# Two interleaved recurrence chains: the second chain's double steps move from the first chain's step 52 to its step 12

## The chip, the cores and the metric

The kernel runs on one core of one Trainium2 chip. The metric is device time in microseconds (us), the median of several runs. One further execution was recorded by the profiler; every duration below comes from that one.

## What is computed

The layer normalises the input per group of channels, runs a diagonal (row) LSTM over it, and adds the result to the input. Cut to what matters:

```python
# x: [16, 128, 64, 64]; _gn: group norm over 32 groups of 4 channels
xs = skew(_gn(x))                      # row i shifted right by i: 127 columns
i_s = einsum('oi,bihw->bohw', w_is, xs) + b_is
def step(carry, ist):                  # one column (a diagonal of the image)
    h, c = carry
    h_shift = pad(h, one row down)[..., :-1]
    gates = ist + w_ss[:, :, 0] @ h_shift + w_ss[:, :, 1] @ h + b_ss
    o, f, i = sigmoid(gates[:3C]);  g = tanh(gates[3C:])
    c_new = f * c + i * g
    h_new = o * tanh(c_new)
_, hs = lax.scan(step, (h0, c0), i_s over its 127 columns)
return x + unskew(hs)
```

The scan has 127 steps, and each needs the hidden state of the step before it. Only the pixels of the diagonal that lie in the image are worked on: step t has min(t, 63) + 1 - max(0, t - 63) rows.

## The kernel before

The 16 images form two independent chains of 8 images (`CH = 2`, `B = 8`), called a (index 0) and b (index 1) here; "a13" is step 13 of chain a. The 128 channels lie on the partitions. A step of a chain has 8 columns for each row of its diagonal, so it is 8 columns wide at t = 0, 128 at t = 15, 512 at t = 63, and shrinks again to 8 at t = 126; chain a carries one column more up to t = 62 (the state of the row that comes in next, which it sets for both chains). A step is "small" (`small(t)`) up to 170 columns, which is up to t = 20 and again from t = 106 on: its four gates then share two banks of PSUM, the bias is added by a matmul (L933), and one ScalarE instruction makes three sigmoids at once (L712) after one tanh (L710). A wide step has a bank for each gate and four ScalarE instructions (L721).

Each step goes through the engines in a ring. TensorE makes the **input products** of the step (L936, 12 matmuls, three for each gate since values are split in a high and a low fp16 half, and four more for the bias in a small step), which need no hidden state, and then its **state products** (24 matmuls, L950 with the high half of h, L954 and L956 with the low half), which need `h_hi` and `h_lo` of the chain's step before. ScalarE makes the gates. VectorE multiplies (L554) and adds (L556) into the cell, ScalarE takes the tanh of the cell (L734), VectorE makes `h_hi` (L563), the full h (L572), and `h_lo` (L578). For a narrow diagonal the addition of x is made by a DMA of GpSimd (L842), for wide ones by VectorE (L589). Beside this runs the **background**: the x columns of the next block of four steps are normalised (VectorE L509 and L521 or L532, ScalarE L700) and split in two halves (ScalarE L687, VectorE L537), a share with each step; of a share, the L537 part falls into the unit that follows the step.

While chain a makes its first 12 steps alone (`LEAD = 12`), the statistics of chain b's images are still being taken on all engines. From then on the two chains take turns. The order is one list, `UNITS`, made by `plan_units()`, and every engine runs through this list in order. The planner appends one step of b ahead of each step of a; from `CATCH_UP` on it appends two, as long as b is more than one step behind. So before, b stays 12 steps behind a up to a51, gains one step with each step of a from a52 on, and is one step behind from a62 on.

`twice(u)` is true for the second step of such a double step: TensorE then makes the input products of the following step of a ahead of the state products of this one. `once_more(u)` is true for the first: VectorE then makes `h_lo` ahead of the background.

Of the kernel before, what the change touches and what calls it, by code (L numbers as in the profile page):

```python
# [26 lines left out]
HEAD = 4  # L27
LEAD = 12
MOMENTS = 11
CATCH_UP = 52  # L30
HALVES = 2
SAMPLE = 64
SCALAR_STATS = (4, 8, 10, 12, 14)
# [61 lines left out]
def plan_units():  # L95
# [3 lines left out]
    for ahead in range(LEAD, STEPS):  # L99
        for _ in range(2 if ahead >= CATCH_UP and ahead - t > 1 else 1):  # L100
            units.append((1, t))
# [950 lines left out]
```

## Time and profile before

| | us |
|---|---|
| median of 3 runs | 1142.66 (1141.87 to 1142.77) |
| the profiled execution | 1141.68 |
| its span in the trace | 1139.9 |
| TensorE busy | 1085.0 (95%) |
| VectorE busy | 935.0 (82%) |
| ScalarE busy | 734.6 (64%) |
| first alternation (a12 with b0) | about 104 us from the span's start |
| double steps (a52 to a62) | about 385 to 580 us from the span's start |

The profiled execution's time is 1.8 us more than its span (this part lies around the span) and 1.0 us below the median. The profile is read by stages: totals hide that the first 160 us and the last 30 us differ from the rest. Where a matmul's duration is listed it is some 0.17 us longer than its share of TensorE, since matmuls are pipelined; for n equal matmuls merged in one row, the spacing is the row's duration less one matmul's, over n - 1.

### The profile page before, as it was taken

To read this page: it belongs to the slowest core of one execution; us is meant where nothing else is said; L and a number is where in the kernel's file an instruction comes from. 1 tells how busy PE (TensorE), PEld (TensorE's weight loads), DVE (VectorE), ACT (ScalarE), POOL (GpSimd) and SP (SyncE) were. 2 spreads that over 40 slices of the span, in tenths; PEclk is the share of its full clock that TensorE was granted. 3 is DMA by queue.
4 is the path that set the end of the run, shared out by engine and by line. 5 is a ranking of instruction groups with operands and counts; after the bars stand their busy time and mean duration, and the time that the engine had idled before them with its cause. 6 is when DMAs were issued, how large, how long until landed. Compare 5 with 4: busy or idle time off the path is not lost.

```text
span 1139.9 us, 23453 instructions
## 1 busy us (share of the span) xinstructions
PE 1085.0 (95%) x9548; PEld 751.7 (66%) x9548; DVE 935.0 (82%) x2260; ACT 734.6 (64%) x1475; POOL 27.1 (2%) x28
## 2 busy tenths in 40 slices
PE   1598999999999999999999999999999999999997
PEld 1256889888766665555444444555566677899997
DVE  7788888888889787977877868697887877888886
ACT  2376677877766666565565656555666777788655
POOL 4000100000000000000000000000000000000011
PEclk9799999999999999999999999999999999999998
DMA  9994313222321312113013020203032022112142
GB/s 365 410 406 154 91 51 86 77 84 93 103 77 35 121 58 97 35 68 139 1 70 139 1 107 27 108 18 116 1 107 76 23 89 79 57 64 64 43 97 57
DMA packets 30203, 110.95 MB, mean 97 GB/s; under 512 B 4240, under 2 KB 7440, under 8 KB 29072
## 3 DMA queue, kind: packets, MB, share of 16 engines
q1 hardware_dynamic: 27504, 105.69, 25.4%
q0 software_dynamic: 2592, 3.77, 2.0%
q8 instruction: 74, 1.21, 0.5%
q14 instruction: 33, 0.27, 0.1%
HBM read 70.06 MB, written 35.62 MB: 93 GB/s over the span
## 4 chain that ended last, share of the span: by engine, by line
PE 80%; DVE 11%; ACT 4%; DMA 2%; issue 2%; SPq 0%; DVEq 0%; ACTq 0%
PE gate L950 35%; PE gate L936 26%; PE gate L954 9%; PE gate L956 9%; DVE stats L417 2%; DVE h_hi L563 1%; ACT cell_g L734 1%; PE gate L880 1%; DVE fio L554 1%; DVE x_lo L537 1%; DMA stage<-in_x 1%; DVE cell_g L556 1%; DVE h_lo L578 1%; DVE h_out L572 1%; DMA bias_in<-in_b_ss 1%
## 5 line engine op out<-in xcount | busy, mean ns | idle before, releaser
L950 PE MATMUL gate<-h_hi,w_t 128*128 128x16 f16 (+40 forms) x4032 | 548.5, 275 | 7.1 <-DVE h_hi L565 3.9
L721 ACT ACTIVATE fio<-gate,bias,down 128x192 f32<-128x192 f32 (+47 forms) x510 | 305.5, 633 | 222.1 <-PE gate L956 220.0
L950 PEld LDWEIGHTS gate<-h_hi,w_t 128*128 128x128 f16 x4032 | 322.0, 98 | 146.1 <-DVE h_hi L565 6.8
L936 PE MATMUL gate<-x_hi,w_t 128*128 128x8 f16 (+34 forms) x2032 | 357.4, 273 | 0.0
L936 PE MATMUL gate<-x_lo,w_t 128*128 128x8 f16 (+34 forms) x1016 | 267.2, 273 | 0.0
L554 DVE TENSOR_TENSOR fio<-fio,cell_g 128x16 f32<-128x16 f32 (+40 forms) x254 | 176.1, 693 | 103.9 <-ACT cell_g L721 91.5
L954 PE MATMUL gate<-h_lo,w_t 128*128 128x16 f16 (+40 forms) x1008 | 243.5, 275 | 2.1 <-DVE h_lo L580 1.0
L956 PE MATMUL gate<-h_lo,w_t 128*128 128x16 f16 (+40 forms) x1008 | 243.3, 275 | 0.0
L936 PEld LDWEIGHTS gate<-x_hi,w_t 128*128 128x128 f16 x2032 | 176.8, 98 | 70.5 <-issue 3.6
L563 DVE TENSOR_TENSOR h_hi<-fio,cell_g 128x8 f16<-128x8 f32 (+40 forms) x254 | 108.7, 428 | 76.0 <-ACT cell_g L734 72.1
L734 ACT ACTIVATE cell_g<-cell_g 128x8 f32<-128x8 f32 (+40 forms) x254 | 105.5, 415 | 86.4 <-DVE cell_g L556 85.3
L687 ACT CAST x_hi<-x_norm 128x384 f16<-128x384 f32 (+18 forms) x169 | 124.1, 734 | 30.4 <-DVE x_norm L532 23.1
L532 DVE TENSOR_SCALAR x_norm<-x_raw,mean,rstd 128x192 f32<-128x192 f32 (+11 forms) x312 | 134.6, 446 | 0.0
L936 PEld LDWEIGHTS gate<-x_lo,w_t 128*128 128x128 f16 x1016 | 99.5, 98 | 33.4
L537 DVE TENSOR_TENSOR x_lo<-x_norm,x_hi 128x384 f16<-128x384 f32 (+18 forms) x169 | 120.6, 714 | 0.3 <-ACT x_hi L687 0.3
L954 PEld LDWEIGHTS gate<-h_lo,w_t 128*128 128x128 f16 x1008 | 93.5, 98 | 38.5 <-DVE h_lo L580 2.4
L556 DVE TENSOR_TENSOR cell_g<-fio 128x8 f32<-128x8 f32 (+40 forms) x254 | 108.7, 428 | 8.7
L956 PEld LDWEIGHTS gate<-h_lo,w_t 128*128 128x128 f16 x1008 | 93.7, 98 | 33.5
L721 ACT ACTIVATE cell_g<-gate,bias,down 128x176 f32<-128x176 f32 (+42 forms) x170 | 108.0, 635 | 11.2 <-PE gate L956 7.2
L578 DVE TENSOR_TENSOR h_lo<-h_out,h_hi 128x8 f16<-128x8 f32 (+40 forms) x254 | 107.3, 422 | 1.8
L572 DVE TENSOR_TENSOR h_out<-fio,cell_g 128x8 f32<-128x8 f32 (+40 forms) x254 | 106.9, 421 | 0.0
L589 DVE TENSOR_TENSOR x_raw<-x_raw,h_out 128x184 f32<-128x184 f32 (+36 forms) x184 | 88.7, 482 | 0.0
(73 smaller groups left out, 458.7 us busy)
## 6 DMA issues: line engine op xcount, KB each, us to landing
stage<-in_x SPq DMA_DIRECT2D x48, 512.0 KB, 12.4
x_raw<-in_x SPq DMA_DIRECT2D x16, 512.0 KB, 14.7
x_raw<-in_x_diag SPq DMA_DIRECT2D x4, 1024.0 KB, 4.7
out_diag<-x_raw SPq DMA_DIRECT2D x4, 1024.0 KB, 4.0
x_raw<-in_x_diag SPq DMA_DIRECT2D x4, 960.0 KB, 4.6
out_diag<-x_raw SPq DMA_DIRECT2D x4, 960.0 KB, 3.7
x_raw<-in_x_diag SPq DMA_DIRECT2D x4, 896.0 KB, 4.4
out_diag<-x_raw SPq DMA_DIRECT2D x4, 896.0 KB, 3.6
```

The lines of the kernel that those rows point to most:

```text
L532: return nc.vector.tensor_scalar(dst, src, mean[:, m:m + 1], rstd[:, m:m + 1], ALU.subtract, ALU.mult)
L537: nc.vector.tensor_tensor(share_ap(x_lo[:, c, parity(k)], c, k)[:, :, :, images], share_ap(x_norm[:, c], c, k)[:, :, :, images], share_ap( ...
L554: nc.vector.tensor_tensor(both, both, cell_g[:, c, :, a:a + n], ALU.mult).then_inc(s_prod, 1)
L556: nc.vector.tensor_tensor(cell_g[:, c, 0, a:a + n], fio[:, c, 0, 0:n], fio[:, c, 1, 0:n], ALU.add).then_inc(s_c, 1)
L563: last = nc.vector.tensor_tensor(h_hi[:, c, B + a:B + a + n], o, tanh, ALU.mult)
L578: last = nc.vector.tensor_tensor(low, h, hi, ALU.subtract)
L687: nc.scalar.copy(share_ap(x_hi[:, c, parity(k)], c, k)[:, :, :, images], share_ap(x_norm[:, c], c, k)[:, :, :, images]).then_inc(s_xhi[c], 1)
L721: last = nc.scalar.activation(out, banks[c][g][:, 0:n], func, bias=bias[:, g:g + 1], scale=down[:, 0:1])
L936: last = nc.tensor.matmul(out[g][:, 0:m], w_t[:, l, g, IS, :], moving, start=not small(t) and number == 0, stop=t == 0 and number == 2, sk ...
L950: nc.tensor.matmul(out[g], w_t[:, l, g, part, :], h_hi[:, c, a + shift:a + shift + n], start=False, stop=False, skip_group_check=True)
L954: nc.tensor.matmul(out[g], w_t[:, 0, g, SHIFT, :], h_lo[:, c, a:a + n], start=False, stop=False, skip_group_check=True)
L956: return nc.tensor.matmul(out[g], w_t[:, 0, g, OWN, :], h_lo[:, c, a + B:a + B + n], start=False, stop=True, skip_group_check=True)
```

## The change

One constant differs:

```diff
-CATCH_UP = 52
+CATCH_UP = 12
```

It takes the double steps of b from a52 to a62 and puts them at a12 to a22. The list of units is then

```
before: ... a11 b0 a12 b1 a13 b2 a14 ... b39 a51 b40 b41 a52 b42 b43 a53 ... b60 b61 a62 b62 a63 b63 ...
now:    ... a11 b0 b1 a12 b2 b3 a13 ... b20 b21 a22 b22 a23 b23 a24 ... b61 a62 b62 a63 b63 ...
```

From b62 on the two lists are the same, and so are all the steps themselves: 254 units, 5250 rows of TensorE's program.

TensorE, the first places where the chains meet; gate_0 are chain a's PSUM banks, gate_1 chain b's, and the last number is the width in columns. Before:

```order
L936 MATMUL gate_1_1<-x_lo,w_t 128x8
L933 MATMUL gate_0_0<-ones,bias_t 128x105
L936 MATMUL gate_0_0<-x_hi,w_t 128x104 x2
L950 MATMUL gate_0_0<-h_hi,w_t 128x105 x4
L950 MATMUL gate_0_1<-h_hi,w_t 128x105 x12
L933 MATMUL gate_1_2<-ones,bias_t 128x16
L936 MATMUL gate_1_2<-x_hi,w_t 128x16 x2
L950 MATMUL gate_1_2<-h_hi,w_t 128x16 x4
L950 MATMUL gate_1_3<-h_hi,w_t 128x16 x12
```

And of the changed kernel:

```order
L936 MATMUL gate_1_1<-x_lo,w_t 128x8
L933 MATMUL gate_1_2<-ones,bias_t 128x16
L936 MATMUL gate_1_2<-x_hi,w_t 128x16 x2
L933 MATMUL gate_0_0<-ones,bias_t 128x105
L936 MATMUL gate_0_0<-x_hi,w_t 128x104 x2
L950 MATMUL gate_1_2<-h_hi,w_t 128x16 x4
L950 MATMUL gate_1_3<-h_hi,w_t 128x16 x12
L950 MATMUL gate_0_0<-h_hi,w_t 128x105 x4
L950 MATMUL gate_0_1<-h_hi,w_t 128x105 x12
L933 MATMUL gate_1_0<-ones,bias_t 128x24
```

The state products of b1 (16 columns) stood behind all of a12 (105 columns); now only the input products of b1 and a12 stand between b0 and them, and a12's state products come after.

VectorE at the same place, from the end of b0 on. Before:

```order
L563 TENSOR_TENSOR h_hi<-fio,cell_g 128x8
L537 TENSOR_TENSOR x_lo<-x_norm,x_hi 128x80x3
L521 TENSOR_TENSOR x_norm<-x_norm,rstd 128x32x4
L554 TENSOR_TENSOR fio<-fio,cell_g 128x2x105
L556 TENSOR_TENSOR cell_g<-fio 128x105
L563 TENSOR_TENSOR h_hi<-fio,cell_g 128x105
L554 TENSOR_TENSOR fio<-fio,cell_g 128x2x16
L563 TENSOR_TENSOR h_hi<-fio,cell_g 128x16
```

And of the changed kernel:

```order
L563 TENSOR_TENSOR h_hi<-fio,cell_g 128x8
L537 TENSOR_TENSOR x_lo<-x_norm,x_hi 128x80x3
L521 TENSOR_TENSOR x_norm<-x_norm,rstd 128x32x4
L554 TENSOR_TENSOR fio<-fio,cell_g 128x2x16
L556 TENSOR_TENSOR cell_g<-fio 128x16
L563 TENSOR_TENSOR h_hi<-fio,cell_g 128x16
L554 TENSOR_TENSOR fio<-fio,cell_g 128x2x105
L563 TENSOR_TENSOR h_hi<-fio,cell_g 128x105
```

Between b0's `h_hi` and b1's first multiplication VectorE had a whole step of a; now it has only the background of b0's unit.

## Rows read from the trace of the kernel before

**Rows 1.** Page: share of each engine, and the granted clock in 40 slices.

```profile
PE 1085.0 (95%) x9548; PEld 751.7 (66%) x9548; DVE 935.0 (82%) x2260; ACT 734.6 (64%) x1475; POOL 27.1 (2%) x28
...
PEclk9799999999999999999999999999999999999998
```

**Rows 2.** Windows: stretch, its length, busy us of each engine, granted clock, DMA.

```profile
core 0: us, PE busy (x) PEld busy (x) DVE busy (x) ACT busy (x) POOL busy (x), PEclk, DMA share, GB/s
100.00:125.00 25.00, 21.53 (x467) 20.27 (x468) 21.12 (x107) 15.65 (x55) 2.58 (x3) 0.93 0.29 68
125.00:150.00 25.00, 22.99 (x411) 21.35 (x409) 21.17 (x85) 16.91 (x51) 1.72 (x2) 1.00 0.26 68
...
388.00:560.00 172.00, 172.00 (x969) 94.55 (x968) 142.07 (x258) 105.55 (x165) 0.00 (x0) 1.00 0.18 69
153.00:250.00 97.00, 96.01 (x1089) 87.56 (x1088) 85.03 (x260) 76.82 (x185) 1.72 (x2) 1.00 0.28 85
250.00:1100.00 850.00, 850.00 (x6007) 554.58 (x6006) 695.35 (x1422) 554.82 (x979) 1.72 (x2) 1.00 0.20 69
```

**Rows 3.** Timeline, VectorE: first multiplication (L554) of b0, b1, b10, b11.

```profile
104.38 0.17 DVE L554 TENSOR_TENSOR fio<-fio,cell_g 128x16 f32<-128x16 f32 x1
...
109.27 0.19 DVE L554 TENSOR_TENSOR fio<-fio,cell_g 128x32 f32<-128x32 f32 x1
...
110.59 0.15 DVE L578 TENSOR_TENSOR h_lo<-h_out,h_hi 128x16 f16<-128x16 f32 x1
...
148.46 0.33 DVE L554 TENSOR_TENSOR fio<-fio,cell_g 128x176 f32<-128x176 f32 x1
...
150.31 0.24 DVE L578 TENSOR_TENSOR h_lo<-h_out,h_hi 128x88 f16<-128x88 f32 x1
...
153.13 0.35 DVE L554 TENSOR_TENSOR fio<-fio,cell_g 128x192 f32<-128x192 f32 x1
```

**Rows 4.** Timeline: ring of a123, 32 columns, to a124's state products.

```profile
1126.70 0.57 PE L950 MATMUL gate<-h_hi,w_t 128*128 128x32 f16 x16
...
1128.14 0.22 DVE L554 TENSOR_TENSOR fio<-fio,cell_g 128x64 f32<-128x64 f32 x1
...
1129.13 0.34 PE L950 MATMUL gate<-h_hi,w_t 128*128 128x24 f16 x7
```

**Rows 5.** Timeline: ring of a9, 81 columns, to a10's state products.

```profile
92.03 0.76 PE L950 MATMUL gate<-h_hi,w_t 128*128 128x81 f16 x16
...
93.77 0.33 DVE L554 TENSOR_TENSOR fio<-fio,cell_g 128x162 f32<-128x162 f32 x1
...
95.35 0.81 PE L950 MATMUL gate<-h_hi,w_t 128*128 128x89 f16 x16
```

**Rows 6.** Timeline: ring of b107, 160 columns, to its h_hi.

```profile
1067.85 1.27 PE L950 MATMUL gate<-h_hi,w_t 128*128 128x160 f16 x16
...
1070.40 0.49 DVE L554 TENSOR_TENSOR fio<-fio,cell_g 128x320 f32<-128x320 f32 x1
...
1071.66 0.33 DVE L563 TENSOR_TENSOR h_hi<-fio,cell_g 128x160 f16<-128x160 f32 x1
```

**Rows 7.** Timeline, TensorE: state products of b12 and b22 (the first half).

```profile
155.35 0.90 PE L950 MATMUL gate<-h_hi,w_t 128*128 128x104 f16 x16
...
218.01 0.80 PE L950 MATMUL gate<-h_hi,w_t 128*128 128x184 f16 x8
```

**Rows 8.** Windows of 4 us around the two falls of the granted clock.

```profile
100.00:104.00 4.00, 2.01 (x49) 1.89 (x50) 3.69 (x22) 2.22 (x8) 0.86 (x1) 1.00 0.55 134
104.00:108.00 4.00, 4.00 (x84) 4.00 (x82) 2.71 (x14) 2.37 (x9) 0.00 (x0) 0.58 0.16 53
108.00:112.00 4.00, 4.00 (x91) 3.61 (x88) 3.59 (x20) 2.82 (x13) 0.00 (x0) 0.99 0.02 4
...
1132.00:1136.00 4.00, 3.68 (x129) 3.49 (x125) 2.73 (x23) 2.12 (x12) 0.00 (x0) 0.51 0.19 57
```

**Rows 9.** Timeline: state products of a12, after the clock fell.

```profile
104.34 1.34 PE L950 MATMUL gate<-h_hi,w_t 128*128 128x105 f16 x16
```

## The prediction

> **What bounds the kernel now.** Begin with the page's shares and its 40 slices [rows 1]: TensorE is busy for 95% of the span at full clock nearly throughout, so what the change can give is looked for in the remaining idle time, and what it can cost in new idle time. Then take stretches [rows 2]. From 250 to 1100 us TensorE is busy for all of 850 us. That holds in 388 to 560 us too, where nearly all of today's double steps lie: 172 of 172 us. So the double steps wait for nothing today, and taking them away there frees no time beyond their own matmuls, which are made elsewhere. The place where TensorE is not the bound is the first alternation: in 100 to 125 us it is busy for 21.5 of 25 us and in 125 to 150 us for 23.0, while VectorE has 21.1 and 21.2. There the steps are narrow, and the ring of one step (TensorE, ScalarE, VectorE, ScalarE, VectorE) sets the pace. It is to this stretch that the change brings its eleven double steps.
>
> **What one double step costs there.** In a double step b' follows b in its own chain, so b' can start its state products only when b's `h_hi` is made. The time from the one to the other is the ring of a step. Three rows show it without another step of the chain in between: 32 columns, from 1126.70 to 1129.13, 2.43 us [rows 4]; 81 columns, from 92.03 to 95.35, 3.32 us [rows 5]; 160 columns, from 1067.85 to the end of `h_hi` at 1071.66 + 0.33 = 1071.99, and with 0.06 us to TensorE's start 4.20 us [rows 6]. What TensorE can do meanwhile is what the order gives it: b's own state products, and the input products of b' and of the next step of a. For 81 columns a matmul takes (0.76 - 0.20) / 15 = 37 ns [rows 5], so b's state products are 24 x 37 = 0.9 us and the input products of b' 16 x 37 = 0.6 us; a's at some 140 columns, 16 x 60 ns (between 37 ns at 81 and 80 ns at 184 columns [rows 5, 7]), are 1.0 us. That is 2.5 us of work for a ring of 3.3 us. For 32 columns it is worse: at (0.57 - 0.18) / 15 = 26 ns [rows 4] 0.6 + 0.4 us, and some 0.8 us of a, 1.8 of 2.4 us.
>
> **The sum.** It goes by VectorE's first multiplication of each step, since that row stands once for each unit.
>
> (1) Eleven new pieces b to b', one ring each. The first step of the double steps is b0, b2, ... b20, with 8, 24, ... 168 columns. On straight lines through the three rings, with 2.3 and 2.4 us for the two narrowest: 2.3 + 2.4 + 2.6 + 2.9 + 3.2 + 3.4 + 3.6 + 3.8 + 3.9 + 4.1 + 4.3 = 36.5 us.
>
> (2) The eleven pairs of today remain: from b' through a12 to a22 and to the next b. Today they take from 104.38 (b0) to 153.13 (b11), 48.75 us [rows 3]. Now each has a step of b that is wider, by 8 columns in the first pair, 16 in the second, up to 88: 528 columns in all. VectorE's share of a b step, first multiplication to the end of `h_lo`, grows from 110.59 + 0.15 - 109.27 = 1.47 us at 16 columns to 150.31 + 0.24 - 148.46 = 2.09 us at 88, 8.6 ns for a column [rows 3]. 528 x 8.6 ns = +4.5 us. If nothing of the added width were felt it would be 0; if TensorE's 40 matmuls bound the pair, it would be 40 x (80 - 46) / 80 = 17 ns for a column, from 46 ns at 104 columns and 80 ns at 184 [rows 7], +9 us. I take the 4.5, as VectorE is the busier of the two for most of this stretch.
>
> (3) What need not be done later. In today's kernel, b11's multiplication leaves b12 to b22 still to be made, at 100% of TensorE. Nine of them (104 to 168 columns) have 40 matmuls, two (176 and 184) have 36. At (0.90 - 0.21) / 15 = 46 ns for 104 columns and (0.80 - 0.24) / 7 = 80 ns for 184 [rows 7], so 59 ns for the middle of the nine and some 78 ns for the two: 9 x 40 x 59 + 2 x 36 x 78 ns = 26.9 us. Go with them.
>
> (4) Idle time of today behind 153 us. TensorE lacks 97.00 - 96.01 = 1.0 us in 153 to 250 us [rows 2]. With b at a's width behind a22 I count on no idle time there: from 1050 to 1100 us, where two chains of equal width run down from 180 to 100 columns, TensorE is full too (part of the 850 us [rows 2]). -1.0 us.
>
> (5) Background. In the order, b's unit carries the `x_lo` of chain a's wider block. That unit now has VectorE waiting for a ring behind it, so this work is hidden, and the pair that follows carries b's narrower block instead. This is worth 0.1 to 0.2 us a pair, -1.5 us; it could be nothing.
>
> Sum: 36.5 + 4.5 - 26.9 - 1.0 - 1.5 = +11.6 us. The profiled execution would then take 1141.68 + 11.6 = 1153.3 us, and the median, 1.0 us above it, 1154.3; I write 1154. Another way to the same: new idle time of TensorE is some 2.2 us a double step by (1) to (3), half of which is the ring's uncovered part, and half that the following step of b is served late by VectorE and ScalarE, which take a's step first.
>
> **The queues that the steps are moved past.** SyncE's stores and loads and GpSimd's adding DMAs follow the same list. Chain b's blocks now finish in half the time, one in some 15 us up to b22; its first load into a used buffer comes behind b14. A store follows an adding DMA, and a load follows the store. That chain would have to last longer than two blocks of the chain, since there are three buffers, to be felt, and it has over 20 us at double pace. I count nothing for it. ScalarE's order inside a unit doesn't change. The wait for the state of the row that comes in is set by a step of a that is always made earlier.
>
> **Rivals.**
>
> *The clock falls (0.17).* In 100 to 104 us TensorE is busy for 2.0 of 4 us, and right behind it the granted clock is at 0.58 of full speed in the mean of 104 to 108 us, so at 1.2 GHz for most of that; it falls again in 1132 to 1136 us, where the steps are at most 24 columns wide [rows 8]. The new triples begin with steps of 8 to 64 columns and more waiting, so the clock could stay down, or fall again, for four or five of them. What it costs is in the wider matmuls: 16 at 105 columns took 1.34 us there against 0.90 us for 16 at 104 at full clock [rows 9, 7], though the former ran only partly slow. At half the clock the 46 ns of such a matmul would be some 91, so a's 24 state products cost 24 x 45 ns = 1.1 us more, and those of b' up to as much once it is over 40 columns wide. Four or five triples at 1.1 to 2 us: +5 to +8 us, 1159 to 1162 us. Against it: 108 to 112 us is back at 0.99, with b1 and b2 at 16 and 24 columns [rows 8].
> The Trainium skill (TensorE: Matmul & The Clock Gate, What's actually happening) says that the engine's default state is the throttled one and that activity releases it; by that rule this stretch, the least busy one at work, is where the clock would be lost, as it is today at 104 us.
>
> *The added steps fill idle time (0.05, the other sign).* In today's first pairs TensorE is idle for part of the time. If the added step of b went into this idle time and its ring were covered, the eleven triples would take TensorE's own work only: today's 48.75 us less some 8 us of idle and slowed time (50 - 44.5 = 5.5 us not busy in 100 to 150 us [rows 2], 4 x 0.42 = 1.7 us at the lower clock [rows 8], and about 1 us that the listed durations hide), plus the 26.9 us, and so the change would give back these 8 and the 1.0 us behind them, -9 us, 1134 us. It needs that a ring is shorter than the matmuls that the order puts beside it. This turns at the width where 24 matmuls of b, 16 of b' and 16 of a last as long as the ring, and the rows have it at 2.5 against 3.3 us for 81 columns, and for 160 at 24 x 69 + 16 x 72 + 16 x 73 ns = 4.0 against 4.2 us. Only the last triples come near it.
>
> *It's a wash (0.08).* The pairs might take up the slack of a preceding ring: VectorE comes out of it without backlog, and today's pairs start with some. If each pair gained 1 us by this, the sum were about +1 us, 1144 us. Against it: where VectorE has no backlog today (b1 to b3, some 3.6 us a pair), pairs aren't shorter than TensorE's work plus the wait.
>
> **How the numbers follow.** The forecast has 0.70. Its own range: (1) 34 to 38, (2) 0 to 9, (5) 0 to -3 give +3 to +19 us with all ends together, and 1147 to 1160 us for what is likely. With the rival of the clock above it the range is 1147 to 1162 us. What a measurement can tell from no change is 0.2%, 2.3 us: faster 0.05, the second rival; same 0.06, most of the third; slower 0.89.
>
> **What would show it.** Right: the window of 250 to 1100 us stays full, and all the loss lies before 200 us; the first multiplication of b22 comes at about 104.4 + 36.5 + 48.75 + 4.5 - 1.5 = 192 to 193 us; TensorE's idle time stands before L950 and is ended by VectorE's `h_hi` (L563), once for each double step, some 1 us each time; from a23 on no idle time. The step (1) is wrong if b to b' takes other than 2.3 to 4.3 us, (2) if b' through a to b differs from today's pair by other than 0.1 to 0.8 us. The clock rival is right if the granted clock is under 0.9 in windows between 108 and 150 us. The whole is wrong if VectorE or a DMA is late behind a22, which would show as idle time between 190 and 300 us, or if TensorE's idle time up to 200 us doesn't grow.

## The result, and the profile after

| | before | after |
|---|---|---|
| median | 1142.37 us (1141.87 to 1142.77, 4 runs) | 1151.70 us (1150.65 to 1151.94, 4 runs) |
| the profiled execution | 1141.68 | 1151.77 |
| its span | 1139.9 | 1150.0 |

The ratio of the runs is 1.0085, with a 95% interval of 1.0073 to 1.0097: the change makes the kernel slower by 9.3 us. 1154 was forecast, 1147 to 1162 was the range.

Where the time went is read from windows of TensorE over the same stretches as in [rows 2]; the columns are those of [rows 2]. Before, 150 to 175, 175 to 200 and 200 to 225 us had 24.3, 25.0 and 24.8 us of TensorE.

```profile
100.00:125.00 25.00, 18.66 (x432) 17.96 (x432) 18.50 (x95) 13.08 (x48) 2.58 (x3) 0.80 0.14 31
125.00:150.00 25.00, 20.37 (x415) 19.82 (x416) 19.32 (x77) 15.48 (x47) 1.72 (x2) 1.00 0.30 68
150.00:175.00 25.00, 21.48 (x330) 20.84 (x327) 18.93 (x67) 14.67 (x39) 2.58 (x3) 1.00 0.36 88
175.00:200.00 25.00, 23.58 (x294) 23.02 (x292) 20.60 (x67) 20.74 (x54) 0.00 (x0) 1.00 0.33 87
200.00:225.00 25.00, 24.30 (x260) 23.55 (x258) 22.45 (x69) 21.00 (x52) 0.00 (x0) 1.00 0.23 69
...
250.00:1100.00 850.00, 850.00 (x5860) 550.04 (x5858) 696.69 (x1413) 555.11 (x975) 1.72 (x2) 1.00 0.20 70
```

In 100 to 125 us TensorE is busy for 18.7 us (before 21.5), in 125 to 150 us for 20.4 (before 23.0), and most of the further idle time lies before 200 us (0.7 us of it in 200 to 225 us, 0.2 before). From 250 to 1100 us it is full, as before. So the loss lies where the double steps now are, and just behind them. VectorE is less busy there as well (18.5 and 19.3 against 21.1 and 21.2 us): it has no more to do, and waits more.

What ends TensorE's new idle time is in its timeline, at the double steps; in brackets the idle time ahead of the instruction, and who ended it:

```profile
110.64 0.19 PE L933 MATMUL gate<-ones,bias_t 128*128 128x32 f16 x1 [1.51 <-DVE x_lo L537]
...
125.19 0.64 PE L950 MATMUL gate<-h_hi,w_t 128*128 128x64 f16 x16 [1.37 <-DVE h_hi L563]
...
139.26 0.85 PE L950 MATMUL gate<-h_hi,w_t 128*128 128x96 f16 x16 [1.33 <-DVE h_hi L563]
...
180.94 0.33 PE L936 MATMUL gate<-x_hi,w_t 128*128 128x176 f16 x2 [1.09 <-ACT fio L712]
```

Each double step from b2 on has such a wait, b20 and b21 two. Seven (1.2 to 1.9 us, but for one of 0.3) stand ahead of the state products of b' (L950) and are ended by `h_hi` of b. Three (b3, b15, b19) stand ahead of the input products, since these steps begin a block whose `x_lo` VectorE has only just made in the unit before. One (b21) is the first wide step of chain b: its input products wait until ScalarE has read b20's gates, since the use of PSUM changes there.

The sum of the prediction went by VectorE's first multiplication of each step (L554). Its rows for b0, b1, a12, b2, and for b22, which answer to [rows 3]:

```profile
104.76 0.17 DVE L554 TENSOR_TENSOR fio<-fio,cell_g 128x16 f32<-128x16 f32 x1
107.06 0.19 DVE L554 TENSOR_TENSOR fio<-fio,cell_g 128x32 f32<-128x32 f32 x1 [0.57 <-ACT fio L712]
108.80 0.38 DVE L554 TENSOR_TENSOR fio<-fio,cell_g 128x210 f32<-128x210 f32 x1 [0.31 <-ACT fio L712]
111.02 0.20 DVE L554 TENSOR_TENSOR fio<-fio,cell_g 128x48 f32<-128x48 f32 x1
...
191.41 0.53 DVE L554 TENSOR_TENSOR fio<-fio,cell_g 128x368 f32<-128x368 f32 x1
```

Here is the point on which the experiments turn: ahead of the multiplication of each b' VectorE has been idle (0.52 to 2.19 us, eleven times), and ahead of that of b2, b4, ... b22, which follow a step of a, it never has been. That suggests that the path runs from b to b' through TensorE, and from a to the next b through VectorE's queue. Between them, from b' to a, the rows leave it open: VectorE was idle ahead of a's multiplication at a12 and a13 (0.31 and 0.65 us), and not at a14 to a22.

### The profile page after: what moved, and what is told of

Its sections match the earlier page's. It is cut to its first block, busy times and chain, and to the rows that moved or that the text cites. A ratio compares the mean times of both kernels' runs of the same rounds, so it can differ in the third digit from the quotient of the medians.

```text
span 1150.0 us, 23443 instructions
## 1 busy us (share of the span) xinstructions
PE 1084.2 (94%) x9548; PEld 753.5 (66%) x9548; DVE 937.4 (82%) x2260; ACT 735.3 (64%) x1475; POOL 27.1 (2%) x28
## 4 chain that ended last, share of the span: by engine, by line
PE 81%; DVE 11%; ACT 4%; DMA 2%; issue 2%; SPq 0%; DVEq 0%; ACTq 0%
PE gate L950 36%; PE gate L936 26%; PE gate L954 9%; PE gate L956 9%; DVE stats L417 2%; DVE fio L554 2%; ACT cell_g L734 1%; DVE h_hi L563 1%; DVE cell_g L556 1%; PE gate L880 1%; DMA stage<-in_x 1%; DVE h_lo L578 1%; DVE x_lo L537 1%; DVE h_out L572 1%; DMA bias_in<-in_b_ss 1%
## 5 line engine op out<-in xcount | busy, mean ns | idle before, releaser
L950 PE MATMUL gate<-h_hi,w_t 128*128 128x64 f16 (+60 forms) x4032 | 549.5, 275 | 13.0 <-DVE h_hi L563 11.5
L721 ACT ACTIVATE fio<-gate,bias,down 128x192 f32<-128x192 f32 (+53 forms) x510 | 305.7, 633 | 239.4 <-PE gate L956 237.3
L950 PEld LDWEIGHTS gate<-h_hi,w_t 128*128 128x128 f16 x4032 | 323.2, 98 | 151.0 <-DVE h_hi L563 15.1
L554 DVE TENSOR_TENSOR fio<-fio,cell_g 128x16 f32<-128x16 f32 (+60 forms) x254 | 176.6, 695 | 107.7 <-ACT cell_g L721 86.4
L954 PE MATMUL gate<-h_lo,w_t 128*128 128x64 f16 (+60 forms) x1008 | 243.4, 275 | 1.9 <-DVE h_lo L580 1.3
L956 PE MATMUL gate<-h_lo,w_t 128*128 128x64 f16 (+60 forms) x1008 | 243.3, 275 | 0.0
L563 DVE TENSOR_TENSOR h_hi<-fio,cell_g 128x8 f16<-128x8 f32 (+60 forms) x254 | 108.8, 428 | 79.9 <-ACT cell_g L734 76.3
L532 DVE TENSOR_SCALAR x_norm<-x_raw,mean,rstd 128x176 f32<-128x176 f32 (+11 forms) x312 | 134.9, 448 | 0.0
L687 ACT CAST x_hi<-x_norm 128x240 f16<-128x240 f32 (+17 forms) x169 | 124.2, 735 | 16.2 <-DVE x_norm L532 10.5
L537 DVE TENSOR_TENSOR x_lo<-x_norm,x_hi 128x240 f16<-128x240 f32 (+17 forms) x169 | 120.8, 715 | 0.3 <-ACT x_hi L687 0.3
L954 PEld LDWEIGHTS gate<-h_lo,w_t 128*128 128x128 f16 x1008 | 93.7, 98 | 36.5 <-DVE h_lo L580 2.0
L556 DVE TENSOR_TENSOR cell_g<-fio 128x8 f32<-128x8 f32 (+60 forms) x254 | 108.7, 428 | 8.7
L721 ACT ACTIVATE cell_g<-gate,bias,down 128x177 f32<-128x177 f32 (+56 forms) x170 | 108.0, 635 | 11.9 <-PE gate L956 8.4
```

Source lines behind the costliest of these rows:

```text
L532: return nc.vector.tensor_scalar(dst, src, mean[:, m:m + 1], rstd[:, m:m + 1], ALU.subtract, ALU.mult)
L537: nc.vector.tensor_tensor(share_ap(x_lo[:, c, parity(k)], c, k)[:, :, :, images], share_ap(x_norm[:, c], c, k)[:, :, :, images], share_ap( ...
L554: nc.vector.tensor_tensor(both, both, cell_g[:, c, :, a:a + n], ALU.mult).then_inc(s_prod, 1)
L556: nc.vector.tensor_tensor(cell_g[:, c, 0, a:a + n], fio[:, c, 0, 0:n], fio[:, c, 1, 0:n], ALU.add).then_inc(s_c, 1)
L563: last = nc.vector.tensor_tensor(h_hi[:, c, B + a:B + a + n], o, tanh, ALU.mult)
L687: nc.scalar.copy(share_ap(x_hi[:, c, parity(k)], c, k)[:, :, :, images], share_ap(x_norm[:, c], c, k)[:, :, :, images]).then_inc(s_xhi[c], 1)
```

## The experiments

Three theories of what a double step costs were told apart. **A, the path changes engines:** b' waits for b's ring, the following a for TensorE behind b', and the next b for VectorE behind a. **B, a price for each:** every early double step costs the same. **C, one engine bounds:** either TensorE's wait is slack of VectorE's order, or VectorE's total work counts. The kernel before had medians of 1142.17, 1142.02 and 1142.11 us on the three occasions; every kernel has the changed one as its base, except the first of experiment 6, which starts from the kernel before.

### 1. Work added in front of b' on TensorE

```diff
+                if twice(u) and t <= 22:
+                    for _ in range(18):        # 54 in the second
+                        nc.tensor.matmul(banks[1][2 * (t % 2)][:, 256:384], w_t[:, 0, 0, OWN, :],
+                                         w_t[:, 0, 1, OWN, :], start=False, stop=False, ...)
                 if t > 0:
                     state_products(u, c, t)
```

> The changed kernel, with 18 more matmuls of 128 columns (about 1.0 us at full clock) in each of the eleven early double steps, ahead of the state products of the second step of b; they write to PSUM columns that nobody reads. Theory (TensorE waits there for a ring that its own work doesn't cover): in the changed kernel's trace TensorE is idle for 0.9 to 1.9 us right there in seven of the eleven, and not there in b1, b3, b15 and b21. So 11 us of added work cost 3 to 4 us, less 1 us or so if the clock no longer falls in 108 to 120 us: 1152 to 1156 us. Rival (the path goes through VectorE's serving order, and TensorE's wait there is slack of any size): 1152 us, no change. Rival (TensorE's work bounds this stretch after all): +11 us, 1163 us.

> The same with 54 added matmuls (3.0 us) in each double step, 33 us in all. Theory: idle time before these state products is 10.5 us in the changed kernel (plus some 1.2 us that the listed durations hide), the rest lies on the path: 33 - 11.7 = about 21 us, 18 to 24 us above the changed kernel, 1170 to 1176 us. Rival (VectorE's order bounds the triples, TensorE's wait is slack): clearly less than 15 us, below 1167 us.

1156.97 us with 18 and 1174.50 us with 54: 5.3 and 22.8 us above the changed kernel. The list of waits (who waited, for whom: us in total, times, the longest) has one line on TensorE's wait for b's `h_hi`, in the changed kernel, with 18, and with 54:

```profile
PE gate L950 <- DVE h_hi L563: 11.5, 14, 1.9
```

```profile
PE gate L950 <- DVE h_hi L563: 5.2, 13, 0.9
```

```profile
PE gate L950 <- DVE h_hi L563: 2.0, 7, 0.3
```

Of the 11 us added first, some 6 vanish in waits and 5 don't; I had expected 3 to 4, since b19 was counted among the steps that wait here, and it is one of those that wait for `x_lo` further ahead. Of 33 us, 10.2 vanish. So the wait is TensorE's idle time on the path: what is put there is free up to its size and costs in full beyond; a wait that was slack of VectorE's order would have taken up more (below 1167 us was that rival's bound).

### 2. The cover taken away

```diff
-                if u == 0 or not twice(u - 1):
-                    input_products(c, t)
-                if twice(u):
-                    input_products(*UNITS[u + 1])
+                input_products(c, t)
```

> The changed kernel, with the input products of a's next step no longer made ahead of the state products of b's second step, but after them, at all eleven double steps. Theory: they fill a wait that is there anyway; moved behind it they delay a by 0.74 to 1.17 us each, 10.5 us in all, of which 4.5 us are taken up since a's first multiplication comes 0.7 to 1.5 us after its last matmul where 0.66 would do: +6 us, 1156 to 1159 us. Rival (the pair b', a, b is bound by VectorE and ScalarE, so that TensorE has time for them): 0 to +1 us, 1152 to 1153 us.

1164.19 us (1163.24 to 1165.66), 12.5 us above the changed kernel where 6 were expected. The input products of a are 10.5 us; none of it was absorbed. The direction holds, the slack of 4.5 us didn't exist, and something came on top. Windows of this kernel, then of the changed one:

```profile
112.00:124.00 12.00, 8.62 (x170) 8.41 (x171) 7.17 (x35) 5.09 (x18) 0.86 (x1) 0.66 0.08 12
...
148.00:160.00 12.00, 10.10 (x139) 9.94 (x138) 8.01 (x31) 6.72 (x19) 0.00 (x0) 0.78 0.13 31
```

```profile
112.00:124.00 12.00, 9.91 (x248) 9.49 (x246) 8.45 (x40) 6.23 (x23) 0.86 (x1) 0.91 0.07 12
...
148.00:160.00 12.00, 10.88 (x182) 10.71 (x179) 7.75 (x29) 7.35 (x21) 1.72 (x2) 1.00 0.36 80
```

The granted clock is 0.66 and 0.78 of full speed where the changed kernel has 0.91 and 1.00: a mean between the two levels, 1.2 and 2.4 GHz. So the rival of the clock is real in this very stretch; the change itself stopped just short of it. How the 12.5 us divide between the delay of a and the slower clock wasn't measured, so this run doesn't show by itself that a is on the path through TensorE from b' on.

### 3. Work added on VectorE, behind a and behind b

```diff
+                if c == 0 and 12 <= t <= 22:             # the other: once_more(u) and t <= 20
+                    nc.vector.bn_stats(stats[:, 0, 0, :], stage[:, 0, 0:448])
```

> The changed kernel with one VectorE instruction more (bn_stats over 448 columns, some 0.53 us, its result unused) at the end of each of a12 to a22. Theory: from a's multiplication to that of b's next step the path runs through VectorE, which in the changed kernel's trace is never idle ahead of the first multiplication of b2, b4, ... b22: eleven times 0.53 us, +5 to +6 us above the changed kernel, 1156.7 to 1157.7 us. Rival (the path is TensorE's wait for the ring alone, and VectorE's queue has slack): 0 to +2 us.

> The same instruction at the end of b0, b2, ... b20, the first steps of the double steps, instead. Theory: from b to b' the path is the ring through TensorE, and VectorE is idle for 0.52 to 2.19 us ahead of each of the eleven multiplications of b': the 0.53 us vanish in it, 0 to +0.7 us above the changed kernel, 1151.5 to 1152.5 us. Rival (VectorE's total work bounds the triples): +5 to +6 us, as with the other place.

Behind a: 1156.37 us (1156.06 to 1156.50), +4.7, a little under the 5 to 6 expected. Behind b: 1152.15 us (1150.68 to 1153.29), +0.5, which can't be told from nothing. The same instruction in the same number, some 5 us in one place and none in the other. VectorE's timeline shows why. Behind a16, ahead of b10:

```profile
139.97 0.62 DVE L677 BATCH_NORM_STATS2 stats<-stage 128x6 f32<-128x448 f32 x1
140.50 0.32 DVE L554 TENSOR_TENSOR fio<-fio,cell_g 128x176 f32<-128x176 f32 x1
```

And behind b10, ahead of b11, in the other kernel:

```profile
139.74 0.60 DVE L677 BATCH_NORM_STATS2 stats<-stage 128x6 f32<-128x448 f32 x1
140.81 0.36 DVE L554 TENSOR_TENSOR fio<-fio,cell_g 128x192 f32<-128x192 f32 x1 [0.47 <-ACT fio L714]
```

Here VectorE still waits 0.47 us for ScalarE's gates (the changed kernel has 0.94 us in this place). Theory A holds with both runs on these two links, and the second form of C, VectorE's total work, falls with them; the first fell in experiment 1. One reservation: in the profiled execution with the load behind a, the granted clock was 0.79 in 132 to 140 us, where the changed kernel and the other load have 1.00, so part of the 4.7 us can be the clock's.

### 4. Where the double steps stand

```diff
-CATCH_UP = 12
+CATCH_UP = 22      # and 32
```

> Double steps from a22 on (b10 to b31, 88 to 256 columns). Theory (a double step costs what TensorE's work in it leaves uncovered of a ring): ring against state products of b, input products of b' and of a: 3.4 - 2.6, 3.6 - 2.9, 3.8 - 3.25, 3.95 - 3.6, 4.1 - 3.9 us, then 1.1 us at b21 (whose input products wait for the reading of b20's gates, where the use of PSUM changes), then nearly nothing: 3 to 4.5 us above the kernel before, 1145 to 1147 us. Rival (each double step has one price by itself, 0.85 us): +9.3 us, 1151.7 us.

> Double steps from a32 on (b20 to b41, 168 to 336 columns). Theory: one wait of about 1.1 us at b21 and nearly none besides: 0 to +1.5 us against the kernel before, 1142.3 to 1143.9 us. Rival (one price for each double step): 1151.7 us.

1152.18 us from a22 on (+10.2, ratio 1.0095, 1.0079 to 1.0110), 1147.20 us from a32 on (+5.2, 1.0049, 1.0036 to 1.0062). Both times came out far above what I expected. The kernel with 22 is as slow as the changed one, and the clock isn't the reason: in its profiled execution the granted clock was at full speed from 90 to 240 us, and yet TensorE was busy for 9.5 us less there than in the kernel before (141.55 us, at 0.99).

```profile
90.00:240.00 150.00, 132.02 (x1983) 122.35 (x1982) 123.88 (x448) 103.97 (x286) 6.88 (x8) 1.00 0.29 82
```

Its timeline has waits at double steps that I had called covered, and so has that with 32; two rows of the first and two of the second:

```profile
175.61 1.17 PE L950 MATMUL gate<-h_hi,w_t 128*128 128x144 f16 x16 [1.77 <-DVE h_hi L563]
...
217.35 0.89 PE L950 MATMUL gate<-h_hi,w_t 128*128 128x208 f16 x8 [0.96 <-DVE h_hi L563]
```

```profile
255.52 0.99 PE L950 MATMUL gate<-h_hi,w_t 128*128 128x240 f16 x8 [1.01 <-DVE h_hi L563]
...
309.15 1.21 PE L950 MATMUL gate<-h_hi,w_t 128*128 128x304 f16 x8 [0.24 <-DVE h_hi L563]
```

The mistake was to take the ring as free-running, from TensorE's last matmul of b on. In a double step it isn't, because b's first multiplication stands in VectorE's queue behind a. The changed kernel's b16 (136 columns) shows it; its last matmul, the gates, the multiplication, and b17's start:

```profile
160.36 0.22 PE L956 MATMUL gate<-h_lo,w_t 128*128 128x136 f16 x1
...
161.05 0.59 ACT L712 ACTIVATE fio<-gate,down 128x408 f32<-128x408 f32 x1
...
162.43 0.44 DVE L554 TENSOR_TENSOR fio<-fio,cell_g 128x272 f32<-128x272 f32 x1
...
164.21 1.18 PE L950 MATMUL gate<-h_hi,w_t 128*128 128x144 f16 x16 [1.46 <-DVE h_hi L563]
```

From the last matmul's end (160.36 + 0.22) to the multiplication it is 1.85 us; in a step that finds VectorE free it is 0.68 at 81 columns (93.77 less the end of a9's last matmul at 92.89 + 0.20) and 0.73 at 160 (b107 of [rows 6]: 1070.40 less 1069.44 + 0.23). So width isn't the cause, and the 1.1 to 1.2 us between belong to a19's unit: for 0.8 us (from the gates' end at 161.05 + 0.59) VectorE was still at a19's `h_lo` and the background, and for the rest ScalarE came late to b16's gates. The wait should vanish only when a step's matmuls outlast this too, which fits: after b37 (304 columns) no wait is left, and in the kernel before, with its first double step at 328 columns, there was none [rows 2]. B falls as well, in its simple form: eleven double steps cost 9.3, 10.2, 5.2 and 0 us as they begin at a12, a22, a32 and a52.

### 5. Parts of the change

```diff
-        for _ in range(2 if ahead >= CATCH_UP and ahead - t > 1 else 1):
+        for _ in range(2 if (ahead < CATCH_UP + 5 or ahead >= 52) and ahead - t > 1 else 1):
```

> Five double steps early, at a12 to a16 (b0 to b9, 8 to 80 columns), the other six at a52 to a57. Theory: up to b10's multiplication the changed kernel has lost 6.3 us (it comes at 137.99 us, b5's of the kernel before at 125.20, and the five steps between are 6.5 us of matmuls that before makes later without idle time). Then a17 to a22 go with wider steps of b than before, which fills some of the idle time of that stretch: 2 to 3 us come back. +3.5 to +5 us, 1146 to 1147.5 us. Rival (the cost is the same for each double step wherever it is early): 5/11 of 9.3 us, +4.2 us, the same time, but then with idle time in 138 to 175 us as long as before's.

The same with `17 <= ahead < 23` in place of `ahead < CATCH_UP + 5`, so that six double steps follow without the first five:

> Double steps at a17 to a22 (b5 to b16, 48 to 136 columns) and from a52 on; none at a12 to a16. Theory (each costs its piece b to b', less the matmuls that need not be made later, less idle time that the wider b fills afterwards): 2.7 + 3.0 + 3.3 + 3.5 + 3.7 + 3.9 = 20.1 us, + 168 columns x 8.6 ns = 1.4 us, - 6 steps of 40 matmuls of 51 ns = 12.2 us, - 2 us of idle time of the kernel before behind 150 us: +7 us, 1148 to 1150 us. Rival (the cost doesn't depend on the place; six elevenths of 9.3 us): +5.1 us, 1147.1 us. Rival (as with the first five, what is lost comes back afterwards): 0 to +1.5 us, 1142 to 1143.5 us.

And with `CATCH_UP + 3`:

> Double steps at a12, a13 and a14 (b0 to b5) and from a52 on, so that b is 9 steps behind in between. Five such steps cost nothing in the end: TensorE lost 4 us more up to a17, and then none of the 4.5 us that the kernel before loses between a17 and a30. Theory: with three, 2 to 2.5 us are lost and 2 to 4 come back, -1.5 to +0.5 us against the kernel before, 1140.5 to 1142.5 us. Rival (each step that b gains costs, and the return needs all five): +1 to +2 us.

Five early: 1142.42 us, ratio 1.0005 (0.9995 to 1.0014), no difference from the kernel before. Six at a17 to a22: 1147.97 us (1147.46 to 1148.26), +5.9. Three early: 1144.18 us, 1.0020 (1.0011 to 1.0029), +2.1. So the first five cost nothing that can be told from noise, and I had expected 3.5 to 5 us of them; with three I expected to be at or under the kernel before, and it is slower. The six, at +5.9, lie at the lower edge of what the sum gives (1148) and above theory B's 1147.1, by too little to tell the two apart.

Windows of the kernel with five, and of that with three:

```profile
100.00:125.00 25.00, 18.58 (x443) 17.71 (x441) 18.43 (x94) 13.13 (x48) 2.54 (x4) 0.80 0.12 25
125.00:150.00 25.00, 23.09 (x453) 22.70 (x450) 20.98 (x84) 17.93 (x53) 2.56 (x3) 1.00 0.36 80
150.00:175.00 25.00, 24.85 (x356) 24.18 (x354) 22.32 (x80) 19.92 (x54) 0.86 (x1) 1.00 0.40 115
175.00:200.00 25.00, 25.00 (x303) 24.80 (x301) 22.59 (x73) 21.18 (x53) 0.86 (x1) 1.00 0.32 93
```

```profile
112.00:116.00 4.00, 3.97 (x79) 3.81 (x77) 2.31 (x11) 1.80 (x7) 0.86 (x1) 0.61 0.17 25
...
150.00:175.00 25.00, 23.57 (x331) 22.27 (x329) 21.79 (x79) 19.55 (x55) 0.86 (x1) 1.00 0.39 108
175.00:200.00 25.00, 24.57 (x301) 23.90 (x299) 21.90 (x71) 20.26 (x50) 0.86 (x1) 1.00 0.32 95
```

With five, TensorE loses 3.0 us more than before in the first window, 18.6 against 21.5 us, and then wins. A likely reason, not tested by itself: with b seven steps behind in place of twelve, each step of b beside a17 and later is 40 columns wider, the alternation has more matmuls for the same order of waits, and TensorE is nearly full from some 135 us on. With three, b is nine steps behind, and TensorE has 1.9 us of idle time left in 150 to 200 us where five have 0.15. That the return depends so much on two steps of lag I can state, not explain. The blocks of the two chains also stand differently to each other in each of these kernels, and this wasn't varied by itself. A rival stands beside it: with three, TensorE's clock fell a second time (0.61 in 112 to 116 us), and with five it didn't (1.00 in the same 4 us), and the two medians differ by 1.8 us only. The kernel with six had such a fall too, 0.79 in 124 to 132 us. What these falls cost wasn't separated.

### 6. TensorE's order in the narrow steps

```diff
+def early(u):
+    if twice(u): return True
+    ...
+    (c, t), (d, s) = UNITS[u], UNITS[u + 1]
+    return c != d and s > 1 and small(t) and small(s) and small(s - 1)
-                if u == 0 or not twice(u - 1):
+                if not early(u - 1):
                     input_products(c, t)
-                if twice(u):
+                if early(u):
                     input_products(*UNITS[u + 1])
```

> The kernel before, with the input products of the next unit made ahead of the state products of this one in all narrow units of the alternation (up to 170 columns, at the start and in the tail), as a double step does. Theory: TensorE's waits there (0.1 to 0.6 us each before the state products, some 4.5 us in all in 104 to 153 us and 3 us in the tail) stand on the ring; filling them starts the other chain's state products earlier, and 2 to 5 us are gained where VectorE isn't the bound: 1137.5 to 1140.5 us. Rival (in these stretches VectorE and ScalarE serve the steps as fast as they can, and TensorE's order doesn't matter): within 1 us of the kernel before.

> The changed kernel with the same change of order. Its head has double steps, which do this already; only the first steps of b after a step of a and the tail are new. Theory: the input products of b are then out of the way when its ring begins, worth up to 0.4 to 1.0 us in each of the triples that TensorE bounds, plus the 1 to 3 us of the tail: 1145 to 1150 us. Rival: within 1 us of the changed kernel, 1151 to 1152.5 us.

On the kernel before: 1143.33 us, 1.0013 (1.0005 to 1.0022), 1.3 us slower. On the changed one: 1157.51 us (1156.81 to 1157.69), 5.8 us slower. Both were meant as gains. Theory A would give a reason, which wasn't read from the traces of these two runs: input products of b put ahead of a's state products delay a, and a, through VectorE, delays the next b. It would be the mirror of experiment 2. No version was found that beats the kernel before.

## Why the prediction was right, and where it wasn't

**What bounds the kernel:** right. 250 to 1100 us is full in both, and so is 212 to 250 us in the changed kernel: the loss is all before 212 us, where 200 was forecast.

**Step (1), eleven pieces b to b':** 36.5 us forecast; the eleven differences of VectorE's rows (the first is 107.06 - 104.76 = 2.30 us, the last 4.03) add up to 35.9, and all lie between 2.3 and 4.3 us as forecast. The reading of the ring from [rows 4 to 6] holds for their size. That the sum came so near is partly luck: from b4 to b12 the pieces are 0.2 to 0.4 us shorter than forecast, and at b2 and b14 to b18 0.1 to 0.5 us longer.

**Steps (2) and (5), the pairs:** 48.75 + 4.5 - 1.5 = 51.75 us forecast. 191.41 - 104.76 - 35.9 = 50.7 us measured. The total is near, the account behind it isn't borne out. The prediction called (2) wrong where a pair differs from today's by other than 0.1 to 0.8 us. With the rows b' to the next b against the same pair of the kernel before, the eleven differences are -0.9, +0.7, -0.1, +0.1, -0.3, +0.5, 0.0, +0.3, -0.2, +0.8 and +1.1 us: only some lie in that range, and they don't grow steadily with the added width of 8 to 88 columns. So 8.6 ns for a column isn't shown as the mechanism, and what set each pair stays open. In the first pair it was in part the clock: the kernel with `CATCH_UP = 22`, which has the same order up to a21 as the kernel before and had no fall there, took 4.13 us from b0 to b1 against 4.89.

**Steps (3) and (4), what isn't done later:** 27.9 us forecast. From b11's multiplication to the end of the span before, it was 1139.9 - 153.13 = 986.8 us; from b22's now 1150.0 - 191.41 = 958.6 us; 28.2 us less.

**The sum:** 35.9 + (50.7 - 48.75) - 28.2 + 0.4 for b0, which comes 0.38 us later, makes +10.1 us, which is the difference of the two profiled executions (1151.77 - 1141.68); 11.6 was forecast. Of these 1.5 us, 1.05 are in (2) with (5), 0.6 in (1), 0.3 in (3) with (4), and b0 takes 0.4 back. The medians differ by 9.3 us, another 0.8 us less, which lies in the spread of the runs.

**What failed:** the cover. The prediction said of rings and matmuls that "only the last triples come near" a ring that is covered, with 4.0 against 4.2 us at 160 columns, as if width alone closed the gap. Width doesn't: b17, at 144 columns, waited 1.46 us, and the kernels with `CATCH_UP` at 22 and 32 have waits up to 304 columns. The prediction had named the other half itself ("the following step of b is served late by VectorE and ScalarE, which take a's step first") without a number for it; it is the 1.1 to 1.2 us of experiment 4. "From a23 on no idle time" was nearly so: 0.6 us at 207 and 211 us. And of the idle times "once for each double step" ahead of L950, the prediction had not seen the three for `x_lo` and the one for PSUM, which stand ahead of the input products. Two of the three lengthened a piece: the state products of b3 began at 112.53, 0.56 us after b2's `h_hi` was there, and those of b15 at 155.03, 0.47 us after b14's, where 0.06 us is the usual distance; at b19 it was 0.06.

**The clock:** the rival had 0.17. The granted clock around the alternation's start, to be read beside [rows 8]:

```profile
100.00:104.00 4.00, 2.27 (x40) 2.08 (x41) 3.15 (x20) 1.95 (x7) 0.86 (x1) 0.56 0.46 100
104.00:108.00 4.00, 4.00 (x87) 4.00 (x85) 3.06 (x19) 1.96 (x9) 0.00 (x0) 0.59 0.16 53
108.00:112.00 4.00, 2.49 (x70) 2.39 (x68) 3.19 (x18) 2.69 (x10) 0.00 (x0) 0.84 0.02 4
112.00:116.00 4.00, 4.00 (x103) 4.00 (x102) 2.13 (x10) 2.01 (x7) 0.86 (x1) 0.73 0.17 25
116.00:120.00 4.00, 2.08 (x61) 1.92 (x58) 3.67 (x17) 1.74 (x8) 0.00 (x0) 1.00 0.03 8
```

The first fall came earlier than before (0.56 in 100 to 104 us, before 1.00), though up to there the two programs are the same. The kernels with `CATCH_UP` at 22 and 32, again with the same order, had none (1.00 in 90 to 240 us). So this fall differs between executions, and isn't the change's. The clock fell once more at 110.7 us, where before it had stayed up, and then no more in this stretch. The piece from b2 to b3, which lies there, took 2.86 us against the 2.4 of its ring, and the pair behind it 4.26 us where the next one took 3.58: some 1 us together, an estimate of the most that this second fall cost, since the wait for b3's `x_lo` lies there as well. That the double steps cost as much without any fall is seen in the kernel with 22. The other rivals, the added steps as filling and the wash, are out: TensorE's idle time grew, and the interval of the ratio, 1.0073 to 1.0097, excludes both a gain and the wash's +1 us.

## What to carry to other kernels

Two interleaved recurrences hide each other's latency only as long as they alternate. A double step lays one ring bare, so put it where one step's matmuls are longer than the ring and than what the other engines still owe the chain beside it: here from some 300 columns on, though five of them at the very start cost nothing measurable in the end. To price such a move, follow one instruction that each unit has exactly once, ask at each of its rows whether its engine had been idle, and test the answer by adding the same small instruction at both kinds of place.

## What the runs showed that I had not expected

Moving 10.5 us of input products behind the waits that had hidden them cost 12.5 us, and with it TensorE's granted clock fell to the lower level again and again in 105 to 160 us (means of 0.66 and 0.78 in 12 us), with the same matmuls but longer waits between. This agrees with the Trainium skill (TensorE: Matmul & The Clock Gate, What's actually happening), which says that the throttled state is the default one and that activity releases it.

An early double step isn't simply a loss: three cost 2.1 us, five nothing that can be told from noise, eleven 9.3 us.
